# Two adaLN transformer layers on eight cores: another order of the setup's loads, later weights in another slot, and key-half differences in attention 1's later quads

## The edit

In the setup the own tokens are loaded in two halves on two queues, ahead of the modulation weights; layer 1's modulation weights are loaded behind the projection weights, and their matmuls stand behind the transposes. The later weights move from slot 3 to slot 17. In attention 1's quads 1 to 3, every second step replaces two of its four half maxima (head 0's) by one apart job and one fused maximum; head 1 keeps two plain ones. The key difference of each quad is one VectorE subtraction.

```diff
@@ -205,7 +205,7 @@
         silu = sb("silu", [P, 3, 2 * BATCH], F32)
         h32 = [sb(f"h32_{c}", [P, CHUNK], F32) for c in range(OWN_CHUNKS)]
 
-        loaded_const, loaded_cols, loaded_wmod = sem("loaded_const"), sem("loaded_cols"), sem("loaded_wmod")
+        loaded_const, loaded_cols, loaded_wmod = sem("loaded_const"), sem("loaded_cols"), [sem(f"loaded_wmod{layer}") for layer in range(2)]
         loaded_qkv = [sem(f"loaded_qkv{t}") for t in range(3)]
         loaded_w_out, loaded_rest = sem("loaded_w_out"), sem("loaded_rest")
         eps_ready, silu_exp, silu_ready, mod_done, mod_ready = (sem(w) for w in ("eps_ready", "silu_exp", "silu_ready", "mod_done", "mod_ready"))
@@ -230,11 +230,14 @@
         @block.sync
         def _(sp):
             sp.dma_start(chip.cols[:], dram["cols"]).then_inc(loaded_cols, 16)
-            sp.dma_start(wmod[:].rearrange("p l k -> p (l k)"), dram["wmod"]).then_inc(loaded_wmod, 16)
+            half = slice(BT // 2, BT)
+            sp.dma_start(first_tokens[:, half, :], x_view[:, half, :]).then_inc(chip.loaded_x[0], 16)
+            sp.dma_start(wmod[:, 0, :], dram["wmod"][:, 0:6 * CH]).then_inc(loaded_wmod[0], 16)
             sp.dma_start(chip.consts[:], dram["consts"]).then_inc(loaded_const, 16)
             for t in range(3):
                 at = slice(t * WIDTH0, (t + 1) * WIDTH0)
                 sp.dma_start(w_qkv_raw[:, at], dram["w_qkv"][:, at]).then_inc(loaded_qkv[t], 16)
+            sp.dma_start(wmod[:, 1, :], dram["wmod"][:, 6 * CH:]).then_inc(loaded_wmod[1], 16)
             sp.dma_start(chip.w_out[:].rearrange("p a c -> p (a c)"), dram["w_out"]).then_inc(loaded_w_out, 16)
             sp.dma_start(chip.trial_bits[:].rearrange("p r j -> p (r j)"), dram["trial_bits"]).then_inc(loaded_rest, 16)
             sp.dma_start(chip.w_router1[:], dram["L1_ffn_Wr"]).then_inc(loaded_rest, 16)
@@ -247,7 +250,7 @@
 
         @block.scalar
         def _(act):
-            act.dma_start(tokens_of(0), x_view[:, 0:BT, :]).then_inc(chip.loaded_x[0], 16)
+            act.dma_start(first_tokens[:, 0:BT // 2, :], x_view[:, 0:BT // 2, :]).then_inc(chip.loaded_x[0], 16)
 
             act.wait_ge(loaded_cols, 16)
             c_cols = chip.cols[:, ROW_AT["c0"][0]:ROW_AT["c0"][0] + 2 * BATCH]
@@ -276,14 +279,16 @@
         @block.tensor
         def _(pe):
 
-            pe.wait_ge(silu_ready, 1)
-
-            pe.wait_ge(loaded_wmod, 16)
-            for layer in range(2):
+            def modulation(layer):
+
+                pe.wait_ge(loaded_wmod[layer], 16)
                 for k in range(6):
                     ins = pe.matmul(mod_psum[layer][:, k * BATCH:(k + 1) * BATCH], wmod[:, layer, k * CH:(k + 1) * CH],
                                     silu[:, 2, layer * BATCH:(layer + 1) * BATCH], start=True, stop=True)
                 ins.then_inc(mod_done, 1)
+
+            pe.wait_ge(silu_ready, 1)
+            modulation(0)
 
             pe.wait_ge(loaded_const, 16)
 
@@ -292,6 +297,7 @@
                 for i in range(CHUNK // P):
                     ins = pe.transpose(h_psum[c][:, i * P:(i + 1) * P], first_tokens[:, c * (CHUNK // P) + i, :], const(chip, "ident"))
                 ins.then_inc(h_turned, 1)
+            modulation(1)
 
             pe.wait_ge(loaded_w_out, 16)
             for pair in range(PAIRS):
@@ -353,7 +359,7 @@
             at = ROW_AT["bq"][0]
             link(nc.vector.tensor_scalar(chip.bqk1[:, 0:2], chip.cols[:, at:at + 2], WS, None, ALU.mult))
 
-            dve.wait_ge(chip.loaded_x[0], 16)
+            dve.wait_ge(chip.loaded_x[0], 32)
             link(nc.vector.tensor_reduce(mean[:], first_tokens[:], AX_X, ALU.add))
             link(nc.vector.tensor_scalar(mean[:], mean[:], 1.0 / CH, None, ALU.mult))
             nc.vector.tensor_tensor(first_tokens[:], first_tokens[:], per_channel(mean), ALU.subtract).then_inc(centred_ready, 1)
@@ -1158,7 +1164,7 @@
                             add_bias(0, u // 2 - 1)
                         elif i == 1:
                             norm(1, u // 2 - 1)
-                        elif i == 3:
+                        elif i == 2 * PAIRS + 1:
                             later_weights(u // 2 - 1)
                         elif i % PAIRS == PAIRS - 2 and batch < BATCH:
                             add_bias(batch, u // 2 - 1)
@@ -1982,8 +1988,11 @@
 def maxima_jobs1(g, m):
 
     if g:
-        return [("max", g, j, m // OWN_CHUNKS, m % OWN_CHUNKS) for j in (2, 3, 0, 1)]
-    return [x for j, k in PAIRED[2 * m:2 * m + 2] for x in (("apart", j, k), ("max", 0, j, k, 0))]
+        k = m // 2
+        if m % 2:
+            return [("apart", g, 0, k), ("max", g, 1, k, 0), ("max", g, 0, k, 0), ("max", g, 1, k, 1)]
+        return [("max", g, j, k, c) for c in range(OWN_CHUNKS) for j in (2, 3)]
+    return [x for j, k in PAIRED[2 * m:2 * m + 2] for x in (("apart", 0, j, k), ("max", 0, j, k, 0))]
 
 
 class Jobs1:
@@ -2006,7 +2015,7 @@
         self.bank, self.before, self.frees = {}, {}, {}
         last, frees, small = {}, [0] * SMALL_BANKS, 0
         for x in order:
-            if x[0] == "apart":
+            if x[0] == "apart" and x[1] == 0:
                 bank = SMALL_BANKS + self.aparts.index(x) % APART_BANKS
             else:
                 bank = small % SMALL_BANKS
@@ -2037,7 +2046,7 @@
         context = [sb(f"context{g}", [P, CHUNK], F32) for g in range(QUADS)]
         maxima = [sb(f"quad_maxima{v}", [P, 4, QUERY_TILES, OWN_CHUNKS], F32) for v in range(2)]
         top = sb("quad_top", [P, 4, QUERY_TILES], F32)
-        apart = sb("keys_apart", [P, CHUNK], F16)
+        apart = [sb(f"keys_apart{v}", [P, CHUNK], F16) for v in range(2)]
         others = [sb(f"others{v}", [P, CHUNK], F32) for v in range(OTHERS)]
         larger = [sb(f"larger{v}", [P, CHUNK], BF16) for v in range(2)]
         minus_max = sb("quad_minus_max", [P, QUERY_TILES, P], F16)
@@ -2110,10 +2119,10 @@
                     ins = pe.matmul(out, xq[g][ROWS1[j], k * P:(k + 1) * P], xk[g][ROWS1[j], c * CHUNK:(c + 1) * CHUNK],
                                     start=True, stop=True, tile_position=(32 * j, 0))
                 elif x[0] == "apart":
-                    _, j, k = x
-
-                    pe.wait_ge(apart_ready, 1)
-                    ins = pe.matmul(out, xq[0][ROWS1[j], k * P:(k + 1) * P], apart[ROWS1[j], :], start=True, stop=True, tile_position=(32 * j, 0))
+                    _, g, j, k = x
+
+                    pe.wait_ge(apart_ready, g + 1)
+                    ins = pe.matmul(out, xq[g][ROWS1[j], k * P:(k + 1) * P], apart[g % 2][ROWS1[j], :], start=True, stop=True, tile_position=(32 * j, 0))
                 else:
 
                     pe.wait_ge(minus_ready, x[1] + 1)
@@ -2205,9 +2214,9 @@
             def above(x):
                 m = aparts.index(x)
                 if m >= OTHERS:
-                    _, j, k = aparts[m - OTHERS]
-
-                    taken(act, ("max", 0, j, k, 0))
+                    _, g, j, k = aparts[m - OTHERS]
+
+                    taken(act, ("max", g, j, k, 0))
 
                 act.wait_ge(job_ready, number[x] + 1)
                 nc.scalar.activation(others[m % OTHERS][:], banks[jobs.bank[x]], ACT.Relu).then_inc(other_ready, 1)
@@ -2216,9 +2225,12 @@
                 for x in steps[t]:
                     if x[0] in ("xq", "xk") or (x[0] == "shift" and t < 0):
                         take(x)
-                    elif x[0] == "apart":
+                    elif x[0] == "apart" and not attending(t):
                         above(x)
                 for half in range(2 if attending(t) else 0):
+                    for x in steps[t]:
+                        if x[0] == "apart" and half == 1:
+                            above(x)
                     if half == 0 and t >= PROBS1_RING:
 
                         act.wait_ge(pv_done, 4 * (t - PROBS1_RING + 1))
@@ -2276,20 +2288,20 @@
                 bank = jobs.bank[x]
 
                 dve.wait_ge(job_ready, number[x] + 1)
-                if g:
+                if ("apart", g, j, k) not in number:
                     nc.vector.tensor_reduce(maxima[g % 2][:, j, k, c:c + 1], banks[bank], AX_X, ALU.max).then_inc(small_free[bank], 1)
                     return
-                m = PAIRED.index((j, k))
+                m = aparts.index(("apart", g, j, k))
                 if m >= 2:
 
-                    taken(dve, ("max", 0, *PAIRED[m - 2], 0))
+                    taken(dve, ("max", *aparts[m - 2][1:], 0))
 
                 dve.wait_ge(other_ready, m + 1)
                 nc.vector.tensor_tensor_reduce(larger[m % 2][:], banks[bank], others[m % OTHERS][:], 1.0, LOWEST, ALU.add, ALU.max,
                                                maxima[g % 2][:, j, k, 0:1]).then_inc(small_free[bank], 1)
 
             def quad_top(g):
-                for x in [x for x in number if x[0] == "max" and x[1] == g][-SMALL_BANKS:]:
+                for x in [x for x in number if x[0] == "max" and x[1] == g][-SMALL_BANKS - 2:]:
```

(18 more changed lines are left out.)

## The computation

```
mod = (_silu(c) @ wmod).reshape(4, 6, 1, -1)           # one wmod per layer
sa, ca, ga, sb, cb, gb = (mod[:, i] for i in range(6))
h = _layernorm(x) * (1 + ca) + sa
x = x + ga * attn(h, ...)
h = _layernorm(x) * (1 + cb) + sb
x = x + gb * ffn(h, ...)
# layer 1's attention: hidden_states (4, 1024, 128), H = 16, HD = 8
q = q * cos_pos + _rotate_half_interleaved(q) * sin_pos
k = k * cos_pos + _rotate_half_interleaved(k) * sin_pos
scores = jnp.einsum('bhqd,bhkd->bhqk', q, k) / jnp.sqrt(jnp.asarray(HD, hidden_states.dtype))
probs = jax.nn.softmax(scores, axis=-1)
ctx = jnp.einsum('bhqk,bhkd->bhqd', probs, v)
```

## The kernel as it stood

| | |
|---|---|
| time, median of 3 runs | 1266.92 us (1266.41 to 1277.28) |
| profiled execution, its own time | 1265.44 us |
| span of its slowest core (core 3) | 1263.6 us |
| TensorE matmuls busy | 1192.9 us, 94% |
| VectorE, ScalarE, GpSimd busy | 886.1 (70%), 739.4 (59%), 856.7 us (68%) |
| granted TensorE clock, setup / attention 0 and its experts / 1058 to 1215 us | 1.00 / 0.99 / 0.92 |
| 1122 to 1162 us: 56 reductions of 512 columns on VectorE | 34.7 us |
| the own tokens, from issue to landing | 9.8 us |
| both modulation weights (768 KB) / constants (583 KB) | 10.2 / 12.0 us |

### Profiler output for the unedited kernel

How to read it: one execution, slowest core, us unless ns; L and a number is a source line. 1 busy time by engine, 2 the same in 40 slices (tenths; PEclk the granted TensorE clock), 3 DMA queues, 4 the chain that set the end, 5 groups by cost and what they waited for, 6 DMA issues and landing times. The chain is left out here.

```text
span 1263.6 us, 25365 instructions; the slowest of 8 cores (1254.6 to 1263.6 us)
## 1 busy us (share of the span) xinstructions
PE 1192.9 (94%) x9724; PEld 522.5 (41%) x9724; DVE 886.1 (70%) x2154; ACT 739.4 (59%) x1025; POOL 856.7 (68%) x598
## 2 busy tenths in 40 slices
PE   4799989999999999999999999999998998988897
PEld 3344444444444444444444444444443334111243
DVE  5776767777777777777777777777737886678245
ACT  3655555555666555555655555665466753567586
POOL 3388786877777787766777777677445762994076
PEclk9799999999999999999999999999998999789999
DMA  8000000000000000000000000000000002220000
GB/s 253 20 10 13 15 10 10 10 10 10 18 10 10 10 2 2 2 2 1 2 1 2 2 1 1 2 1 1 2 1 1 1 1 100 58 60 9 1 1 9
DMA packets 11371, 21.22 MB, mean 17 GB/s; under 512 B 1116, under 2 KB 5468, under 8 KB 10996
## 3 DMA queue, kind: packets, MB, share of 16 engines
q1 hardware_dynamic: 10212, 19.08, 5.0%
q10 hardware_dynamic: 1040, 0.52, 0.2%
HBM read 19.34 MB, written 0.26 MB: 16 GB/s over the span
## 5 line engine op out<-in xcount | busy, mean ns | idle before, releaser
L1140 POOL TENSOR_TENSOR total<-total,probs 128x1024 f32<-128x1024 f32 (+3 forms) x279 | 456.9, 1638 | 20.7 <-POOL total L1140 0.4
L984 ACT ACTIVATE probs<-pair_banks 128x1024 f32<-128x1024 f32 (+3 forms) x352 | 268.4, 794 | 197.0 <-PE pair_banks L825 133.7
L1272 DVE CUSTOM_DVE_ANT_0 masked<-pair_banks,consts_sb 128x256 bf16<-128x256 f32 (+3 forms) x512 | 220.2, 487 | 74.4 <-PE pair_banks L865 74.4
L836 PE MATMUL o<-probs,values 128*64 128x512 f32 (+3 forms) x1408 | 255.5, 488 | 0.0
L1140 POOL TENSOR_TENSOR total<-probs 128x1024 f32<-128x1024 f32 x31 | 73.2, 2360 | 197.5 <-ACT probs L984 197.5
L1275 DVE TENSOR_REDUCE maxima<-pair_banks 128x2 f32<-128x1024 f32 x128 | 152.6, 1214 | 36.9 <-PE pair_banks L865 36.7
L1710 POOL TENSOR_TENSOR hidden_low<-active,hidden_high 128x512 f16<-128x512 f32 x100 | 116.5, 1171 | 77.6 <-ACT hidden_high L1677 72.3
L836 PEld LDWEIGHTS o<-probs,values 128*64 128x64 f32 x1408 | 82.4, 136 | 112.6 <-issue 111.7
L808 PE MATMUL pair_banks<-q_high,k_high 64*128 64x512 f16 (+3 forms) x768 | 126.9, 327 | 1.6 <-DVEq L1263 1.1
L812 PE MATMUL pair_banks<-q_low,k_high 64*128 64x512 f16 (+3 forms) x768 | 125.2, 323 | 0.0
L810 PE MATMUL pair_banks<-q_high,k_low 64*128 64x512 f16 (+3 forms) x768 | 125.1, 323 | 0.0
(11 more groups left out here) (353 smaller groups left out, 2356.5 us busy)
## 6 DMA issues: line engine op xcount, KB each, us to landing
w_raw<-in_w SPq DMA_DIRECT2D x16, 256.0 KB, 2.7
mlp_raw<-in_up SPq DMA_DIRECT2D x9, 256.0 KB, 2.7
mlp_raw<-in_down SPq DMA_DIRECT2D x9, 256.0 KB, 2.7
xT<-in_xT SPq DMA_DIRECT2D x1, 2048.0 KB, 13.3
w_qkv_raw<-in_w_qkv SPq DMA_DIRECT2D x3, 512.0 KB, 12.1
tokens<-in_L_attn_x SPq DMA_DIRECT2D x3, 512.0 KB, 12.2
rope_sb<-in_rope SPq DMA_DIRECT2D x1, 1536.0 KB, 6.5
wmod<-in_wmod SPq DMA_DIRECT2D x1, 768.0 KB, 10.2
```

Source lines behind the costliest of these rows:

```text
L836: pe.matmul(o_psum[DH0 * s:DH0 * (s + 1), c, q0 - c * CHUNK:q0 - c * CHUNK + n], v[i % 2][:, j, s, :], probs_of(i, u)[:, s, :], start=(j = ...
L984: nc.scalar.activation(probs_of(i, u), src[:, :, 0:unit(u)[3]], ACT.Exp, scale=SCALE).then_inc(probs_ready, 1)
L1140: nc.gpsimd.tensor_tensor(acc, so_far, probs_of(i, u), ALU.add).then_inc(added, 1)
L1272: nc.vector.tensor_tensor_reduce(masked[turn.bank][:, s, here], src[:, s, here], const(chip, "mask_strip")[:, CHUNK - n:], 1.0, LOWEST, AL ...
```

## Measured

New time over old: 1.0188, so slower.

| | before | changed |
|---|---|---|
| median (lowest to highest) of the runs | 1272.1 us (1266.41 to 1450.43, 4 runs) | 1292.72 us (1290.27 to 1294.46, 4 runs) |
| ratio | | 1.0188, 95% interval 1.0138 to 1.0238 |
| profiled span, slowest core | 1263.6 us (core 3) | 1291.7 us (core 2) |
| first product of attention 0 starts | 26.1 us | 23.6 us |
| first and last scores of attention 1 start | 1093.2, 1184.1 us: 90.9 us | 1100.6, 1211.0 us: 110.4 us |

Some executions of every kernel here, such as the 1450.43 us of the kernel before, run with one die at a lower clock for long; medians count them, ratios leave them out. The change is slower, by 1.4 to 2.4%.

A forecast was written before the change was run, and what follows sets the result against it. TensorE (PE) was taken to bound most of the span, but not where the change acts. 1266.9 + 9 - 1.5 - 1 = 1273.4, put at 1272 us since PE's wait may partly cover existing idle time; range 1261 to 1280.

The forecast's parts named there:

- The mechanism of the wait: Attention 1's changed steps: last maximum waits for the bank the Relu reads, issued about 2.1 us after the scores, not 1.24.
- Its size: Attention 1: +0.85 us per plain changed step, 0.1 us less for the following step, about +9 us over 12 steps.
- The strongest other way that the prediction named: Attention 1: early Relu lets VectorE's relief count in half the steps, giving 4 us instead, time 1260 us.
- Slot 3: Attention 0: later weights leave slot 3's 2.6 us wait on GpSimd's addition; slot 17 may pass the deadline; -1.5 us net.
- setup: Before attention 0: end hangs on third projection weights, 1.3 us of transfers moved behind; second modulation's matmuls return part; -1 us.

## Review

### Why the prediction was wrong

The main cause of the slower time is attention 1's part of the change: with it alone the kernel took 1286.81 us against 1265.6 before, with the other two parts alone 1262.5 us. It costs in two ways. TensorE waits about 10 us longer on every core. And TensorE's granted clock falls to half: for 7 us on the cores that come off best, beyond the first 8 to 10 us that the kernel before has too, for 20 to 50 us on others; and the slowest core sets the time. "Scores" below is the time from the first to the last scores of attention 1 on one core; a changed step is one with the key-half difference (the "apart" job).

- **What failed is a term that the sum did not have: the granted clock.** The prediction costed the longer step at full clock and did not ask what more idle time does to TensorE's clock, although the table of the profile before had it at 0.92 from 1058 to 1215 us. In the profile before, the clock was at half for the first 8 to 10 us of the scores on seven cores (19 us on the slowest, which took 90.9 us for the scores), then full to their end, but for one short fall on one core. In two profiled executions of the changed kernel it was at half for 20 to 50 us at a stretch on nine of sixteen cores; their scores took 104 to 112 us, those of the other seven 98.7 to 100.4. At half clock a changed step takes 4.70 us instead of 3.39 (on core 2 of the profile after, from the scores at 1163.23 us to those at 1167.93). The proof is the run in which three more matmuls per changed step filled the wait: the step stayed 3.40 us long, no core had a long fall, and the kernel took 1271.16 and, again, 1270.88 us, beside 1287.14 us for the changed kernel in the same call. So 16 us of the 20 us of loss in that call are what the long falls cost.
- **The mechanism of the wait was right.** The prediction said that the four jobs of a changed step share three small PSUM banks, so the last maximum must wait for the Relu, which stands behind the first exponential; about 2.1 us after the scores instead of 1.24. Measured: 2.08 us, released by the Relu, and a step of 3.39 us instead of 2.55, hence +0.84 us (forecast +0.85). With only the order of the jobs changed, so that nothing in the step needs that bank, the step took 2.70 us.
- **Its size was close.** Forecast: +9 us over 12 steps, 0.1 us of each given back by the following step. Step by step, core 0 of the changed kernel's second profile against core 0 before: ten of the twelve changed steps were longer, six by 0.85 us (one of them by 1.07, at the end of the fall told below) and four, in which ScalarE also copies a spread, by 1.19 to 1.30 us, 10.1 us in all; the first two fall into the half clock at the start of the scores and were 0.4 us shorter together. Of the following steps two were 0.12 us shorter, the rest as long as before. That is +9.5 us. The scores of this core took 98.7 us against 86.9, +11.8 us; the other 2.3 us are a fall of the clock to half for 7 us (0.57 from 1139 to 1147 us), which every core whose scores took 98.6 to 98.8 us had.
- **That 1272 us is what the kernel takes without the long falls (1271.16 and 1270.88 us) is partly luck.** The sum started from a time in which the slowest core of the kernel before had itself lost some 4 us to the clock (scores of 90.9 us against 86.4 to 87.1 on six cores). The upper bound of 1280 us held no clock loss. The strongest other way that the prediction named, VectorE's relief counting in half of the steps, did not happen: at full clock no changed step was shorter than before.
- **Slot 3 and setup came out near the forecast.** Forecast -1.5 us for moving the later weights from slot 3 to slot 17: the wait of 2.6 us on GpSimd's addition in slot 3 went, one of 1.8 us in slot 17 came, and all of TensorE's waits on this addition went from 3.8 to 2.9 us; from the first to the last projection product of attention 0 the cores took 844.4 us instead of 845.8 (medians). Forecast -1 us for the setup: the first product starts at 23.6 us instead of 25.4 (medians; 0 to 3.8 us earlier when the cores are compared one by one). The setup's end did hang on the third projection weights, which ScalarE took up at 15.73 instead of 18.25 us, 2.5 us earlier and not 1.3; the first product followed 7.9 us later both times, so the second modulation's matmuls gave nothing back. Together the two parts changed the time from 1265.6 to 1262.5 us, a gain that its interval (ratio 0.9935 to 1.0015) does not separate from none.
- **In one execution something else was added.** In the profiled execution of the first measurement all eight cores ran at 0.81 of the clock from about 951 to 1099 us, and their first scores start at 1100.6 to 1103.1 us, against 1085.4 to 1090.6 us when the same kernel ran again (clock 0.97 to 0.99 there, 1287.14 us). It is missing with either part alone too, so it is not put down to the change. Nor does it explain the median of 1292.72 us: in the other three runs of that measurement, 1290.27 to 1294.46 us, the fastest core took 1264.6 to 1267.3 us, as in the repeat (1264.3), and only here 1281.9. The Trainium skill ("TensorE: Matmul & The Clock Gate", "Seeing it yourself") tells of a peak-current limiter that takes a die to 13/16 of the clock, 0.81, once three of its cores run dense matmuls. The level agrees with the trace's 0.81 on all cores; the condition does not by itself, since in the same trace all eight cores had full clock from 50 to 940 us, with TensorE busy for 881 of these 890 us. The cause no run here shows.

What stays open: what exactly decides whether the clock falls. The Trainium skill ("TensorE: Matmul & The Clock Gate", "What's actually happening") says that a monitor watches how busy TensorE is and gates its clock; that agrees with the changed kernel, where TensorE was busy 4.93 of 8 us before the fall, and with the filled wait, where it was busy 6.93 and then 5.95 us there and the clock stayed. But core 2 of the first profile was busy 5.14 of 8 us from 1128 to 1136 us, and its clock stayed for the next 8 us; with the apart job third, so that TensorE idled less, five of eight cores fell as well, in both of its profiled executions; and with two matmuls of filling in that order six did, one of them at half clock for 42 us, for 32 of them with TensorE busy throughout. That the clock makes the difference is shown, and that three matmuls in the wait keep it up in this kernel; a rule that forecasts the fall is not.

### What to carry to other kernels

A job keeps its bank until the engine that reads it comes to it; before adding one to a ring, count which later job of the same step needs that bank, and where the reader stands in its own engine's order. Moving work from the engine that is full to one that is nearly full (ScalarE had two exponentials, 1.94 us together, in a step of 2.55) paid nothing here: in the better of the two orders tried a pair of steps still took 5.26 us against 5.10. And added idle time of TensorE cost twice in this kernel: once as a wait on every core, and once as the clock that it took away on some, of which the slowest sets the time.

### What the runs showed of the hardware

- Three matmuls of no use, in a step that stayed as long as it was, made the kernel 16 us faster (1270.88 against 1287.14 us), and its runs closer together (1270.49 to 1272.17 us in five against 1279.99 to 1291.26 us in three).
- Half clock can last although TensorE is busy throughout: 32 us with 8.00 of 8 us busy in each stretch (the order with the apart job third and two matmuls of filling, one core).
- Cores of one execution with the same program took 98.7 us or 106 to 112 us for the same stage, by their clock alone.
- Two loads of 256 KB on two queues, ahead of the modulation weights, landed 3.3 and 5.9 us after their issue; the same 512 KB as one load beside others took 9.8 us.
